# A conditioned adapter on one core: second weight stream in transfers of two tiles, ring of two slots, and an earlier release of held stores

## The chip, the cores and the metric

One core of one Trainium2 chip. The time is the device time of one execution in microseconds (us); the median of several runs counts. The profile is of one execution. Its engines are PE (TensorE, matrix products), DVE (VectorE), ACT (ScalarE) and SP (SyncE), which here only issues transfers. Sixteen DMA engines move the data of all queues. The queue that SP issues on is q1 in the profile, the one that ACT issues on is q10.

## What is computed

```python
dWd = ((h_lang @ Wdd.T + bdd) * 0.1).reshape(B, BN, D)      # B=16, BN=128, D=512
dWu = ((h_lang @ Wdu.T + bdu) * 0.1).reshape(B, D, BN)
down = relu(einsum('bld,bnd->bln', x, Wd + dWd) + bd)       # L=512
return x + einsum('bln,bdn->bld', down, Wu + dWu) + bu
```

For each of 16 batches two weight matrices are made from a condition vector of 128 numbers, then used on that batch's 512 rows. Everything is float32. `Wdd` and `Wdu` have 65536 x 128 numbers each, 33.5 MB; x and the output are 16.8 MB each. So about 102 MB cross between HBM and SBUF.

## The kernel before

**Tiles.** `Wdd` and `Wdu` are cut into 32 tiles of 128 x 2048 numbers (1 MB, 8 KB in each partition), or 16 pairs of tiles. For each pair PE makes 16 records of matmul (8 for each half) into a PSUM buffer `gen_ps` (line 130 for `Wdd`, in `gen_wdd`; line 140 for `Wdu`, in `gen_wdu`). DVE turns the result (line 220) and adds the base weights (line 223), in `weights`. There are two such PSUM buffers, used in turn. x is held whole in SBUF in 8 halves of 2 MB; the last four double as slots of the `Wdd` ring until `Wdd` is used up.

**Order on PE.** First all pairs of `Wdd`; then, as x arrives, the first product for 16 batches (`down`, line 148) with pairs 0 to 3 of `Wdu` between; then four chapters c = 0 to 3 of 128 output columns. In chapter c, four times: one pair of `Wdu` for chapter c + 1 (pairs 4 to 15; chapter 3 has none), then the second product for four batches (`up`, line 159, 8 matmul records). DVE follows in the same order, adding x and bias into x's place (`add_x`, line 239).

**Transfers in.** SP issues, in program order: 16 transfers of `Wdd` (2 MB each, 16 KB runs, line 100), the 8 halves of x (2 MB each, 16 KB runs, line 88), and 32 transfers of `Wdu` (1 MB each, 8 KB runs, line 94, in `load_wdu`). The ring for `Wdu` has `RING = 4` slots of one tile. Tile t may be issued when PE has counted `generated` past tile t - 4; PE counts after each half pair. Tiles 0 to 3 are issued among the last halves of x.

**Transfers out.** ACT issues the stores (line 270, in `store`): 1 MB for each four batches of a chapter, in smaller pieces in chapter 3, each after DVE's `out_ready`. Stores 0 to 4 (chapter 0, and the first of chapter 1) go out as they are ready. Ahead of the sixth there is one more wait, for the last tile of `Wdu` to have landed, so that the other 11 MB of stores are held back until then.

**Ends.** ACT's last instruction waits for all stores to have landed.

Of the kernel before, what the change touches and what calls it, by code (L numbers as in the profile page):

```python
# [6 lines left out]
P = 128  # L7
# [5 lines left out]
NQ = P // QUAD  # L13
BANK = 512
# [3 lines left out]
PAIRS = TILES // 2  # L18
CH_TILES = TILES // DCH
CH_PAIRS = PAIRS // DCH  # L20
RING = 4
SLOTS = 4
GEN_BANKS = 2
MAIN_BANKS = 4
# [3 lines left out]
def build(nc, wdd, wdu, bases, small, x, out):  # L28
# [4 lines left out]
    with ExitStack() as ctx:  # L33
# [9 lines left out]
        neck = sbuf("neck", [P, BATCH, DCH * NECK])  # L43

        wu = sbuf("wu", [P, 2, BATCH, P])
        ring = sbuf("ring", [P, RING, TILE])
        turned = sbuf("turned", [P, 2, 2 * BANK])
        base = sbuf("base", [P, DIM])
        small_sb = sbuf("small_sb", [P, QUAD + 1 + DCH])
# [35 lines left out]
        @block.sync  # L85
        def _(sp):
            def load_x(q, h):
                sp.dma_start(x_half(q, h), x[q, h]).then_inc(x_loaded[q][h], 16)

            def load_wdu(t):  # L90
                if t >= RING:

                    sp.wait_ge(generated, TILES + t - RING + 1)
                sp.dma_start(ring[:, t % RING, :], wdu[t]).then_inc(wdu_loaded[t % RING], 16)

            for p in range(PAIRS):
                if p >= SLOTS:

                    sp.wait_ge(generated, 2 * (p - SLOTS) + 2)
                sp.dma_start(wdd_slot(p % SLOTS), wdd[p]).then_inc(wdd_loaded[p % SLOTS], 16)  # L100
                if p == PAIRS - 3:
                    load_x(0, 0)
            load_x(0, 1)
            for h in range(CP):
                load_x(1, h)
            for s in range(SLOTS):

                sp.wait_ge(generated, TILES - 2 * SLOTS + 2 * s + 2)
                load_x(2 + s // CP, s % CP)
                if s == 1:  # L110
                    load_wdu(0)
                    load_wdu(1)
                if s == 2:
                    load_wdu(2)
                    load_wdu(3)
            for t in range(RING, TILES):
                load_wdu(t)

        @block.tensor
        def _(pe):  # L120
            def refill(p):
                if p >= GEN_BANKS:
                    pe.wait_ge(gen_turned, p - GEN_BANKS + 1)

            def gen_wdd(p):
                refill(p)
                pe.wait_ge(wdd_loaded[p % SLOTS], 16 * (p // SLOTS + 1))
                for h in range(2):
                    for j in range(NQ):
                        last = nc.tensor.matmul(gen_ps[p % GEN_BANKS][QUAD * j:QUAD * j + QUAD, h * BANK:h * BANK + BANK],  # L130
                                                cond_t, wdd_cols(p % SLOTS, h, j), start=True, stop=True)
                    last.then_inc(generated, 1)

            def gen_wdu(m):
                refill(PAIRS + m)
                for h in range(2):
                    t = 2 * m + h
                    pe.wait_ge(wdu_loaded[t % RING], 16 * (t // RING + 1))
                    for j in range(NQ):
                        last = nc.tensor.matmul(gen_ps[m % GEN_BANKS][QUAD * j:QUAD * j + QUAD, h * BANK:h * BANK + BANK],  # L140
                                                cond_t, ring[:, t % RING, j * BANK:(j + 1) * BANK], start=True, stop=True)
                    last.then_inc(generated, 1)

            def down(b, h):
                if h == 0 and b >= MAIN_BANKS:
                    pe.wait_ge(relu_done, b - MAIN_BANKS + 1)
                for c in range(CP * h, CP * h + CP):
                    last = nc.tensor.matmul(main_ps[b % MAIN_BANKS][:, :], neck[:, b, c * NECK:(c + 1) * NECK],  # L148
                                            x_sb[:, b // QB, c, b % QB, :], start=(c == 0), stop=(c == DCH - 1))
                if h == CP - 1:  # L150
                    last.then_inc(down_done, 1)

            def up(c, b):
                u = c * BATCH + b
                if u < MAIN_BANKS:
                    pe.wait_ge(relu_done, BATCH)
                else:
                    pe.wait_ge(out_ready, u - MAIN_BANKS + 1)
                nc.tensor.matmul(main_ps[u % MAIN_BANKS][:, :], wu[:, c % 2, b, :],  # L159
                                 neck[:, b, :], start=True, stop=True).then_inc(up_done, 1)  # L160

            pe.wait_ge(small_loaded, 16)
            for p in range(PAIRS - 1):
                gen_wdd(p)

            pe.wait_ge(x_loaded[0][0], 16)
            pe.wait_ge(weights_ready, PAIRS // 2)
            down(0, 0)
            down(1, 0)
            gen_wdd(PAIRS - 1)  # L170
            down(2, 0)
            down(3, 0)
            pe.wait_ge(weights_ready, PAIRS)
            pe.wait_ge(x_loaded[0][1], 16)
            for b in range(QB):
                down(b, 1)
            for h in range(CP):
                pe.wait_ge(x_loaded[1][h], 16)
                for b in range(QB, 2 * QB):
                    down(b, h)  # L180
            pe.wait_ge(x_loaded[2][0], 16)
            for b in range(2 * QB, 3 * QB):
                down(b, 0)
            gen_wdu(0)
            pe.wait_ge(x_loaded[2][1], 16)
            for b in range(2 * QB, 3 * QB):
                down(b, 1)
            gen_wdu(1)
            pe.wait_ge(x_loaded[3][0], 16)
            for b in range(3 * QB, 4 * QB):  # L190
                down(b, 0)
            gen_wdu(2)
            pe.wait_ge(x_loaded[3][1], 16)
            down(12, 1)
            down(13, 1)
            gen_wdu(3)
            down(14, 1)
            down(15, 1)

            for c in range(DCH):  # L200
                for k in range(CH_PAIRS):
                    if c < DCH - 1:
                        gen_wdu((c + 1) * CH_PAIRS + k)
                    if k == 0:

                        pe.wait_ge(weights_ready, PAIRS + (c + 1) * CH_PAIRS)
                    for b in range(k * QB, k * QB + QB):
                        up(c, b)

        @block.vector  # L210
        def _(dve):
# [4 lines left out]
                dve.wait_ge(base_made, which + 1)  # L216

            def weights(p, dst, col):
                dve.wait_ge(generated, 2 * p + 2)
                nc.vector.transpose(turned[:, p % 2, :], gen_ps[p % GEN_BANKS][:, :]).then_inc(gen_turned, 1)  # L220
                dve.wait_ge(gen_turned, p + 1)
                delta = turned[:, p % 2, :].rearrange("p (q b) -> p b q", b=QUAD)[:, 0:BATCH, :]
                nc.vector.scalar_tensor_tensor(out=dst, in0=delta, scalar=DELTA_SCALE,  # L223
                                               in1=base[:, col:col + 2 * PER].unsqueeze(1)
                                               .to_broadcast([P, BATCH, 2 * PER]),
                                               op0=ALU.mult, op1=ALU.add).then_inc(weights_ready, 1)
# [31 lines left out]
        @block.scalar  # L258
        def _(act):
            act.dma_start(small_sb[:, :], small).then_inc(small_loaded, 16)  # L260
            act.dma_start(wu[:, 1].rearrange("p b n -> p (b n)"), bases).then_inc(bases_loaded, 16)
            act.wait_ge(small_loaded, 16)
            for b in range(BATCH):
                act.wait_ge(down_done, b + 1)
                nc.scalar.activation(neck[:, b, :], main_ps[b % MAIN_BANKS][:, :], ACT.Relu, bias=bd_col)\  # L265
                    .then_inc(relu_done, 1)

            def store(c, q, b, n):
                act.wait_ge(out_ready, c * BATCH + q * QB + b + n)
                act.dma_start(out[c, q, :, b:b + n, :], x_sb[:, q, c, b:b + n, :]).then_inc(out_stored, 16)  # L270

            for c in range(DCH - 1):
                for q in range(QUADS):
                    if c == 1 and q == 1:

                        act.wait_ge(wdu_loaded[RING - 1], 16 * (TILES // RING))
                    store(c, q, 0, QB)
            for q in range(QUADS - 1):
                store(DCH - 1, q, 0, 2)
                store(DCH - 1, q, 2, 2)  # L280
            store(DCH - 1, QUADS - 1, 0, 2)
            store(DCH - 1, QUADS - 1, 2, 1)
            store(DCH - 1, QUADS - 1, 3, 1)
            act.wait_ge(out_stored, 16 * ((DCH - 1) * QUADS + 2 * QUADS + 1))
# [38 lines left out]
```

## Time and profile before

| | |
|---|---|
| median of 3 runs | 255.91 us (255.22 to 256.42) |
| the profiled execution | 255.22 us, its span 253.4 us |
| PE busy | 194.0 us (77% of the span) |
| DVE busy | 118.2 us |
| ACT busy | 12.2 us |
| moved by DMA | 101.84 MB, 402 GB/s over the span |
| SP's queue q1 | 83.89 MB, 8064 packets |
| ACT's queue q10 | 17.85 MB, 3312 packets |

How to read it: the span runs from the first to the last instruction; the execution's own time is 1.8 us longer. Busy shares are means over stages that have different limits, so the views by stretch of time count for more than the totals. A DMA packet in the records is one run of contiguous bytes in one partition (8 or 16 KB here) or one count on a semaphore (16 for each transfer): 24 transfers of 128 runs of 16 KB, 32 of 128 runs of 8 KB, and 56 times 16 counts are the 8064 packets of q1.

### The profile page before, as it was taken

How to read it: one execution, taken by the hardware profiler on the slowest of the kernel's cores; microseconds unless marked ns; L12 is line 12 of the kernel's file. 1: busy time of each engine (PE TensorE's matmuls, PEld its weight loads, DVE VectorE, ACT ScalarE, POOL GpSimd, SP SyncE). 2: the span in 40 equal slices, each digit the busy share in tenths (PEclk: the TensorE clock that was granted, in tenths of full speed). 3: DMA queues.
4: the chain of work that ended last, by engine and by line, in shares of the span. 5: the costliest groups of instructions: out<-in, count | busy, mean ns of one | idle time of the engine just before them, and what ended most of it. 6: DMA issues, size and time to landing. Idle time of an engine off the chain costs nothing.

```text
span 253.4 us, 1834 instructions
## 1 busy us (share of the span) xinstructions
PE 194.0 (77%) x768; PEld 64.1 (25%) x768; DVE 118.2 (47%) x130; ACT 12.2 (5%) x17; POOL 0.2 (0%) x4
## 2 busy tenths in 40 slices
PE   0547474557535499999999999997599999999940
PEld 0001110111100134444343333332133233334410
DVE  0044636343373034000033044996467978999850
ACT  0000000000000001404022022000000000000000
POOL 0000000000000000000000000000000000000000
PEclk9999959768797599999999999999869999999995
DMA  7999999999999999999999699999999999979997
GB/s 247 432 436 416 434 432 419 434 429 416 440 427 424 429 424 432 434 411 434 412 428 397 255 340 365 370 383 425 425 431 429 419 429 416 370 291 419 414 404 299
DMA packets 11383, 101.84 MB, mean 402 GB/s; under 512 B 1392, under 2 KB 1392, under 8 KB 2544
## 3 DMA queue, kind: packets, MB, share of 16 engines
q1 hardware_dynamic: 8064, 83.89, 79.5%
q10 hardware_dynamic: 3312, 17.85, 17.2%
q8 instruction: 6, 0.10, 0.2%
q14 instruction: 1, 0.01, 0.0%
HBM read 84.95 MB, written 16.78 MB: 401 GB/s over the span
## 4 chain that ended last, share of the span: by engine, by line
PE 57%; DMA 38%; DVE 1%; issue 0%; SPq 0%
DMA x_sb<-wdd 28%; PE main_ps L148 22%; PE main_ps L159 18%; DMA ring<-wdu 10%; PE gen_ps L140 10%; PE gen_ps L130 7%; DVE turned L220 0%; DVE x_sb L239 0%; SPq L100 0%
## 5 line engine op out<-in xcount | busy, mean ns | idle before, releaser
L220 DVE STREAM_TRANSPOSE turned<-gen_ps 128x1024 f32<-128x1024 f32 x32 | 40.0, 1250 | 106.0 <-PE gen_ps L140 62.7
L130 PE MATMUL gen_ps<-x_sb,small_sb 128*32 128x512 f32 x256 | 47.2, 874 | 44.3 <-DMA x_sb<-wdd 32.5
L159 PE MATMUL main_ps<-neck,wu 128*128 128x512 f32 x128 | 60.2, 620 | 0.0
L148 PE MATMUL main_ps<-x_sb,neck 128*128 128x512 f32 x128 | 56.6, 598 | 0.0
L239 DVE SCALAR_TENSOR_TENSOR x_sb<-main_ps,small_sb,x_sb 128x512 f32<-128x512 f32 x64 | 44.6, 745 | 2.6 <-PE main_ps L159 1.1
L140 PE MATMUL gen_ps<-ring,small_sb 128*32 128x512 f32 x256 | 32.3, 614 | 5.3 <-DMA ring<-wdu 5.3
L159 PEld LDWEIGHTS main_ps<-neck,wu 128*128 128x128 f32 x128 | 24.1, 196 | 37.1 <-issue 31.4
L148 PEld LDWEIGHTS main_ps<-x_sb,neck 128*128 128x128 f32 x128 | 23.9, 191 | 33.6 <-issue 33.6
L130 PEld LDWEIGHTS gen_ps<-x_sb,small_sb 128*32 128x32 f32 x256 | 9.6, 137 | 80.0 <-issue 46.8
L223 DVE SCALAR_TENSOR_TENSOR wu<-turned,base 128x512 f32<-128x512 f32 x16 | 16.6, 1040 | 0.5
L223 DVE SCALAR_TENSOR_TENSOR neck<-turned,base 128x512 f32<-128x512 f32 x16 | 16.6, 1034 | 0.6
L140 PEld LDWEIGHTS gen_ps<-ring,small_sb 128*32 128x32 f32 x256 | 6.4, 110 | 28.0 <-issue 19.6
L265 ACT ACTIVATE neck<-main_ps,small_sb 128x512 f32<-128x512 f32 x16 | 10.9, 687 | 43.0 <-PE main_ps L148 43.0
L213 DVE SCALAR_TENSOR_TENSOR base<-wu 128x512 f32<-128x512 f32 x2 | 1.4, 692 | 16.4 <-DMA wu<-bases 16.4
L265 ACT ACT_TABLE_LOAD x1 | 1.3, 1283 | 100.6 <-PE main_ps L148 100.6
L314 POOL MEMSET const-bfloat16-1.0<- 128x1 bf16 x1 | 0.1, 102 | 0.0
L314 POOL MEMSET const-uint8-127<- 128x1 uint8 x1 | 0.1, 101 | 0.0
L314 POOL MEMSET const-float32-0.0<- 128x1 f32 x1 | 0.1, 98 | 0.2 <-issue 0.2
L314 POOL MEMSET const-float32-1.0<- 128x1 f32 x1 | 0.1, 98 | 0.0
## 6 DMA issues: line engine op xcount, KB each, us to landing
x_sb<-wdd SPq DMA_DIRECT2D x16, 2048.0 KB, 17.2
ring<-wdu SPq DMA_DIRECT2D x32, 1024.0 KB, 9.1
x_sb<-x SPq DMA_DIRECT2D x8, 2048.0 KB, 34.9
out<-x_sb ACTq DMA_DIRECT2D x12, 1024.0 KB, 9.4
out<-x_sb ACTq DMA_DIRECT2D x7, 512.0 KB, 9.6
wu<-bases ACTq DMA_DIRECT2D x1, 1024.0 KB, 15.2
out<-x_sb ACTq DMA_DIRECT2D x2, 256.0 KB, 8.7
small_sb<-small ACTq DMA_DIRECT2D x1, 18.5 KB, 8.3
```

The lines of the kernel that those rows point to most:

```text
L130: last = nc.tensor.matmul(gen_ps[p % GEN_BANKS][QUAD * j:QUAD * j + QUAD, h * BANK:h * BANK + BANK], cond_t, wdd_cols(p % SLOTS, h, j), st ...
L140: last = nc.tensor.matmul(gen_ps[m % GEN_BANKS][QUAD * j:QUAD * j + QUAD, h * BANK:h * BANK + BANK], cond_t, ring[:, t % RING, j * BANK:(j ...
L148: last = nc.tensor.matmul(main_ps[b % MAIN_BANKS][:, :], neck[:, b, c * NECK:(c + 1) * NECK], x_sb[:, b // QB, c, b % QB, :], start=(c == ...
L159: nc.tensor.matmul(main_ps[u % MAIN_BANKS][:, :], wu[:, c % 2, b, :], neck[:, b, :], start=True, stop=True).then_inc(up_done, 1)
L213: nc.vector.scalar_tensor_tensor(out=base[:, :], in0=raw[:, 2 * which + 1, :], scalar=DELTA_SCALE, in1=raw[:, 2 * which, :], op0=ALU.mult, ...
L220: nc.vector.transpose(turned[:, p % 2, :], gen_ps[p % GEN_BANKS][:, :]).then_inc(gen_turned, 1)
L223: nc.vector.scalar_tensor_tensor(out=dst, in0=delta, scalar=DELTA_SCALE, in1=base[:, col:col + 2 * PER].unsqueeze(1) .to_broadcast([P, BAT ...
L239: nc.vector.scalar_tensor_tensor(out=xo, in0=main_ps[u % MAIN_BANKS][:, :], scalar=small_sb[:, BU + c:BU + c + 1], in1=xo, op0=ALU.add, op ...
L265: nc.scalar.activation(neck[:, b, :], main_ps[b % MAIN_BANKS][:, :], ACT.Relu, bias=bd_col)\
L314: nc = bacc.Bacc("TRN2", target_bir_lowering=False, num_devices=1, dynamic_dma_scratch_size=2048)
```

## The change

`Wdu` is laid out in DRAM in pairs of tiles, like `Wdd`, and loaded in 16 transfers of 2 MB with 16 KB runs. The ring has two slots of 16 KB in each partition in place of four of 8 KB, so it takes the same space. PE waits once for a pair, not once for each half, and counts `generated` once for a pair, after its last matmul; all waits on that count are rewritten to match. Pair m of `Wdu` may be issued when pair m - 2 has been used whole. Pairs 0 and 1 are issued at the places where tiles 0, 1 and 2, 3 were. The wait ahead of the sixth store is for pair 14, the last but one, in place of the last tile.

```diff
-RING = 4
+RING = 2
-        ring = sbuf("ring", [P, RING, TILE])
+        ring = sbuf("ring", [P, RING, 2 * TILE])
-            def load_wdu(t):
-                if t >= RING:
-                    sp.wait_ge(generated, TILES + t - RING + 1)
-                sp.dma_start(ring[:, t % RING, :], wdu[t]).then_inc(wdu_loaded[t % RING], 16)
+            def load_wdu(m):
+                if m >= RING:
+                    sp.wait_ge(generated, PAIRS + m - RING + 1)
+                sp.dma_start(ring[:, m % RING, :], wdu[m]).then_inc(wdu_loaded[m % RING], 16)
...
-                    sp.wait_ge(generated, 2 * (p - SLOTS) + 2)
+                    sp.wait_ge(generated, p - SLOTS + 1)
...
-                sp.wait_ge(generated, TILES - 2 * SLOTS + 2 * s + 2)
+                sp.wait_ge(generated, PAIRS - SLOTS + s + 1)
                 load_x(2 + s // CP, s % CP)
                 if s == 1:
                     load_wdu(0)
+                if s == 2:
                     load_wdu(1)
-                if s == 2:
-                    load_wdu(2)
-                    load_wdu(3)
-            for t in range(RING, TILES):
-                load_wdu(t)
+            for m in range(RING, PAIRS):
+                load_wdu(m)
...
             def gen_wdu(m):
                 refill(PAIRS + m)
+                pe.wait_ge(wdu_loaded[m % RING], 16 * (m // RING + 1))
                 for h in range(2):
-                    t = 2 * m + h
-                    pe.wait_ge(wdu_loaded[t % RING], 16 * (t // RING + 1))
                     for j in range(NQ):
                         last = nc.tensor.matmul(...)
-                    last.then_inc(generated, 1)
+                last.then_inc(generated, 1)
...
             def weights(p, dst, col):
-                dve.wait_ge(generated, 2 * p + 2)
+                dve.wait_ge(generated, p + 1)
...
                     if c == 1 and q == 1:
-                        act.wait_ge(wdu_loaded[RING - 1], 16 * (TILES // RING))
+                        act.wait_ge(wdu_loaded[(PAIRS - 2) % RING], 16 * ((PAIRS - 2) // RING + 1))
                     store(c, q, 0, QB)
```

## Rows read from the trace of the kernel before

**Rows 1.** The page's part 2: GB/s moved, in 40 slices of the span.

```profile
GB/s 247 432 436 416 434 432 419 434 429 416 440 427 424 429 424 432 434 411 434 412 428 397 255 340 365 370 383 425 425 431 429 419 429 416 370 291 419 414 404 299
```

**Rows 2.** Windows: busy time by engine, PE's clock, DMA share and GB/s by stretch.

```profile
core 0: us, PE busy (x) PEld busy (x) DVE busy (x) ACT busy (x) POOL busy (x), PEclk, DMA share, GB/s
40.00:60.00 20.00, 11.71 (x64) 2.46 (x64) 8.67 (x9) 0.00 (x0) 0.00 (x0) 0.74 1.01 430
143.00:147.00 4.00, 4.00 (x22) 1.24 (x21) 0.97 (x1) 0.00 (x0) 0.00 (x0) 1.00 0.32 70
167.00:200.00 33.00, 28.67 (x114) 9.33 (x103) 22.71 (x28) 0.00 (x0) 0.00 (x0) 0.90 1.01 426
200.00:221.00 21.00, 20.01 (x92) 6.37 (x91) 17.60 (x24) 0.00 (x0) 0.00 (x0) 1.00 1.01 421
221.00:224.00 3.00, 3.00 (x8) 1.14 (x6) 2.97 (x4) 0.00 (x0) 0.00 (x0) 1.00 0.17 66
224.00:242.00 18.00, 18.00 (x54) 7.55 (x54) 16.25 (x23) 0.00 (x0) 0.00 (x0) 1.00 1.00 415
```

**Rows 3.** The chain that ended last: start us, length us, what.

```profile
167.96 14.61 DMA ring<-wdu
...
226.24 17.38 PE main_ps L159 x40
```

**Rows 4.** ACT's stores: all issues (first to last start), one issue (timeline), landings.

```profile
L270 ACTq DMA_DIRECT2D out<-x_sb x21: 338/338/1267, 162.0 to 244.4; - x21
...
223.05 0.34 ACTq L270 DMA_DIRECT2D out<-x_sb  x1
...
out<-x_sb ACTq DMA_DIRECT2D x1, 1024.0 KB, 3.9
...
out<-x_sb ACTq DMA_DIRECT2D x2, 256.0 KB, 8.7
```

**Rows 5.** Timeline of SP's queue: single issues of wdu tiles 8, 9, 30, 31.

```profile
145.16 0.33 SPq L94 DMA_DIRECT2D ring<-wdu  x1
...
146.02 0.33 SPq L94 DMA_DIRECT2D ring<-wdu  x1
...
214.47 0.33 SPq L94 DMA_DIRECT2D ring<-wdu  x1
...
215.33 0.33 SPq L94 DMA_DIRECT2D ring<-wdu  x1
```

**Rows 6.** DMA view: us from issue to landing of tiles 8, 30 and 31.

```profile
ring<-wdu SPq DMA_DIRECT2D x1, 1024.0 KB, 4.9
...
ring<-wdu SPq DMA_DIRECT2D x1, 1024.0 KB, 6.1
...
ring<-wdu SPq DMA_DIRECT2D x1, 1024.0 KB, 7.7
```

**Rows 7.** Timeline of PE: start, length, instructions, and idle time before them.

```profile
167.83 3.70 PE L159 MATMUL main_ps<-neck,wu 128*128 128x512 f32 x8
...
174.03 1.07 PE L140 MATMUL gen_ps<-ring,small_sb 128*32 128x512 f32 x8 [1.50 <-DMA ring<-wdu]
...
182.61 1.94 PE L140 MATMUL gen_ps<-ring,small_sb 128*32 128x512 f32 x8 [2.82 <-DMA ring<-wdu]
184.48 5.80 PE L159 MATMUL main_ps<-neck,wu 128*128 128x512 f32 x8
...
224.32 1.92 PE L140 MATMUL gen_ps<-ring,small_sb 128*32 128x512 f32 x16
```

**Rows 8.** DMA view, 9 to 14 us: queue, packets, MB, share; q10 loads `bases`.

```profile
q1 hardware_dynamic: 83, 1.36, 63.4%
q10 hardware_dynamic: 90, 0.74, 34.8%
```

**Rows 9.** DMA view, 169 to 175 us: q1 loads wdu, q10 stores.

```profile
q1 hardware_dynamic: 174, 1.29, 51.0%
q10 hardware_dynamic: 174, 1.29, 51.0%
```

More of the change, by code:

```diff
@@ L131, in gen_wdd @@
                                                 cond_t, wdd_cols(p % SLOTS, h, j), start=True, stop=True)
-                    last.then_inc(generated, 1)
+                last.then_inc(generated, 1)
             def gen_wdu(m):
                 refill(PAIRS + m)
+                pe.wait_ge(wdu_loaded[m % RING], 16 * (m // RING + 1))
                 for h in range(2):
-                    t = 2 * m + h
-                    pe.wait_ge(wdu_loaded[t % RING], 16 * (t // RING + 1))
                     for j in range(NQ):
                         last = nc.tensor.matmul(gen_ps[m % GEN_BANKS][QUAD * j:QUAD * j + QUAD, h * BANK:h * BANK + BANK],
-                                                cond_t, ring[:, t % RING, j * BANK:(j + 1) * BANK], start=True, stop=True)
-                    last.then_inc(generated, 1)
+                                                cond_t, ring[:, m % RING, (h * NQ + j) * BANK:(h * NQ + j + 1) * BANK],
+                                                start=True, stop=True)
+                last.then_inc(generated, 1)
             def down(b, h):
@@ L306 @@
         "wdd": lay(wdd.reshape(PAIRS, 2, COND, TILE).transpose(0, 2, 1, 3).reshape(PAIRS, COND, 2 * TILE)),
-        "wdu": lay(wdu.reshape(TILES, COND, TILE)),
+        "wdu": lay(wdu.reshape(PAIRS, 2, COND, TILE).transpose(0, 2, 1, 3).reshape(PAIRS, COND, 2 * TILE)),
         "bases": lay(np.concatenate([bases[0], bases[1], bases[2], bases[3]], axis=1)),
```

## Prediction

> **What bounds the kernel now.** I read the slices first [rows 1]: 410 to 440 GB/s nearly all the way, with three dents, at the start, around 140 to 165 us and near 222 us. A kernel that moves bytes at one level rate is bound by DMA, except in its dents; so the question for each edit is what it does to the dents. The windows give their size [rows 2]. From 167 to 200 us, where loads and stores run together, the DMA engines are busy all the time at 426 GB/s; from 200 to 221 us loads of `Wdu` alone move at 421; from 224 us on stores alone at 415. Between 221 and 224 us the DMA share is 0.17. From 143 to 147 us it is 0.32.
>
> The chain of waits seems to speak against this: it runs through loads of `Wdu`, for 14.6 us from 168 us on, and in the end through PE until 243.6 us [rows 3]. But what follows on PE's end decides. The last stores are issued at 243.6 and 244.4 us and land 8.7 us later (median of the two), while a 1 MB store issued into an empty queue, at 223.05, landed after 3.9 us [rows 4]. At 415 GB/s that one moved for 2.5 us, so it had 1.4 us of latency; a 256 KB store needs 0.6 us of movement and would land some 2.0 us after issue. The last store therefore stood about 6.7 us behind other stores. So PE may end up to 6.7 us later before it matters, and each us that DMA finishes its work sooner shortens the run, until that slack is used up.
>
> **The release.** The last tile is issued at 215.33 and lands 7.7 us later [rows 5, 6], at 223.0, and ACT issues the sixth store at 223.05 [rows 4]. The hole is the wait for that landing, plus the start of the stores. With the new wait the release comes with pair 14's landing, while pair 15 (2.1 MB, 4.9 us at 430 GB/s) is queued behind it, and there is work to issue: PE is in the last quarter of chapter 2 at 224.32 [rows 7], so six of the held 1 MB stores are ready, 15 us of movement. The hole closes: (1 - 0.17) x 3.0 = **-2.5 us** [rows 2]. It can't be more, since only idle time is saved. Behind ACT's wait stand the 16 held stores and nothing else.
>
> **16 KB runs.** `Wdd` in 16 KB runs moves at 430 GB/s, `Wdu` in 8 KB runs at 421 [rows 2]. Only pairs 7 to 15 count, 18.9 MB: loads before them run into holes (143 to 147 and smaller ones up to 165) and would only lengthen these. 18.9 MB is 44.8 us at 421 and 43.9 at 430, at most -0.9 us. With stores between, 8 KB runs already reach 426, so I take **-0.6**, bounds 0 and -0.9. This trace shows no fixed cost of a transfer in a full queue: 421 GB/s in transfers of 1 MB leaves no room for one. The Trainium skill, page "DMA: Bandwidth & Descriptors", section "Anatomy of one DMA — SWDGE (gpsimd) path", fits a transfer at 2.0 us plus its bytes at 436 GB/s (on a path that this kernel doesn't use); by that nine transfers fewer would give an estimated 18 us in place of 0.6.
>
> **The later release of ring slots.** So far PE frees half a pair after eight matmuls; now the slot is free after 16. Tiles 8 and 9 were issued at 145.16 and 146.02 [rows 5]; pair 4 can be issued at 146.02. DMA is idle at that moment [rows 2], so the stream starts 0.86 us later, and as each following pair is issued at a time set by PE until about 162 us, it stays that much behind until the stores fill the queue: **+0.9 us**, bounds 0 (if the next holes absorb it) and +0.9.
>
> The second place is the end of the stream. Tile 8, issued alone, landed after 4.9 us; tile 30, at 214.47, after 6.1 [rows 5, 6]. So its issue came 1.2 us before the queue would have run dry. Pair 15 is issued where tile 31 was, 0.86 us later, which leaves 0.3 us; DMA running 0.6 us faster from the point above turns it into a hole of 0.3. **+0.3 us**, bounds 0 and 1.1: in the first case the stream is as late as PE, in the other the first 0.9 us late start is made up and PE late by some tenths.
>
> **Sharing with the stores.** Where two queues compete, they alternate run by run: from 169 to 175 us 174 packets each, 1.29 MB each [rows 9]; at 9 to 14 us, with 16 KB runs in q1 against 8 KB in q10, 83 against 90 packets but 1.36 against 0.74 MB [rows 8]. So the wider runs give the loads two thirds of DMA beside a store, not half. A pair then takes 4.9 x 1.5 = 7.35 us beside stores, not 9.8. PE needs 1.92 + 3.70 = 5.6 us for a pair and its `up`s [rows 7], so it waits about 1.8 us at each of pairs 8 to 11, until the five free stores are through at about 203 us. Before, it waited 1.50 and then 2.82 us; after the second wait it ran slower for the next 8 us, 1.94 us for eight matmuls in place of 1.07 and 5.80 for the `up`s in place of 3.70 [rows 7], and lost 3.0 us by that. I put none of this into the sum: both queues have work in this stage, bytes of either kind are moved at 426 GB/s, and which come first doesn't alter when all are through. What it does is to bring PE to pair 12 about as early as before. If that cover were gone (no store waiting while PE is late), each us that PE is late there would be a us of idle DMA.
>
> At the end pair 15 competes with the released stores. Tile 30 landed at 220.6 [rows 5, 6], so tile 29 some 2.5 us before, at 218.1; less the 0.6 of the wider runs, pair 14 lands at about 217.5. Then some 1.9 MB of pair 15 are left, since a landing comes a little behind its bytes. At two thirds of 430 GB/s they take 6.6 us, less if the stores start late: pair 15 lands between 223.5 and 226; PE has used it at 224.32 before. PE ends 0 to 1.7 us later, within the slack of 6.7 less the 1.9 us gained.
>
> **At no cost.** PE waits for a whole pair: where it waits, the second half's matmuls (1.07 us) are no longer hidden by the second half's arrival; only DMA's end counts, see above. Half as many issues at 0.33 us on SP [rows 5], which has nothing else to do. The counts on `generated` ride on matmuls; the waits of DVE, and of SP for `Wdd` and x, are met by the same last matmul of a pair as before. On SP only further loads stand behind a load that waits, in the same order.
>
> **Sum.** -2.5 - 0.6 + 0.9 + 0.3 = **-1.9 us**. The profiled execution took 255.22 us (span 253.4, 1.8 us around it) and would take 253.3. It is the lowest of the three runs; against their median of 255.91 the forecast is **254.0 us**. The terms' bounds give -3.4 and -0.5, or 252.5 to 255.4.
>
> **Rivals.** (1) PE becomes the bound after 203 us. Four waits of 1.8 us lie between 1.50, after which PE kept its clock, and 2.82, after which it fell. If it falls at pair 11, PE loses 3.0 us when stores no longer fill the queue; tile 30's margin of 1.2 us and what the two thirds gave PE (about 0.5) cover some of it, and 1.3 us remain as idle DMA: -0.6, **255.3 us**. For it: both ends of the row that decides are near. Against it: before, PE lost the same 3.0 us at 182 to 190 and the hole didn't come. Chance 0.20.
>
> (2) The loads get no more than half beside stores. Then the 1.9 MB of pair 15 that are left take 8.9 us at 213 GB/s, it lands at 227 with the lag, and PE starts it 3 us late, falls to the lower clock, and loses 3.0 more: it ends 6.1 us late, at 250.5 with 2.0 for the last store behind it, 252.5 instead of 253.1: **255.3 us**. Rows 8 speak against it. Chance 0.06.
>
> (3) **Slower.** Six ready stores crowd the load out. The place is the release; the point is where pair 15 lands later than about 228 us (lateness 3.7 plus 3.0 of clock equals the slack). If the shares are turned round, one third for the load, the 1.9 MB take 13.3 us, pair 15 lands at 231.5, PE is 7.2 + 3.0 late, ends at 254.6, and the last store lands at 256.6 rather than 253.1: +3.5, **259.4 us**. For it: the stores have six transfers queued against one. Against: rows 8 and 9 show that turns, not queue lengths, decide. Chance 0.05.
>
> (4) Each transfer has a fixed cost that two tiles share. Alone, 1 MB took 4.9 us from issue to landing, 2.4 more than its movement at 430 GB/s; nine times that is 22 us, **234 us**. The fit of the Trainium skill named above speaks for it. Against: a DMA share of 1.01 with transfers of 1 MB [rows 2]. Chance 0.01. That the change doesn't do what it says has no place here: slot 0 counts pair 14 as its eighth landing, which is what ACT's wait names.
>
> **How the numbers follow.** Forecast 0.66, rivals 0.20, 0.06, 0.05, 0.01, and 0.02 for a gain beyond the bounds. A measurement of this kernel can tell about 0.5%, 1.3 us, from no change. Of the forecast's span, nearly all lies beyond -1.3; with rival 4 and the rest, faster is 0.68. Rivals 1 and 2 and the weak end of the forecast are same: 0.26. Slower: 0.06. The range takes the terms' bounds and goes up to rivals 1 and 2 with the spread of the runs (0.6): 252.5 to 256.0.
>
> **What would show it.** In the profile after: ACT's sixth store issued at 217 to 218.5 us; no stretch of DMA below 0.9 between 167 and 250 us but at most half a us around 216; the hole from 143 us 0.9 us longer; pair 4 issued at about 146.0; in a window with both queues busy, q1 with about twice the bytes of q10; waits of PE for `Wdu` of 1 to 2 us at four pairs; pair 15 used before 226.5. Wrong it would be if the hole closes and a new one of a like size opens between 203 and 217, if PE's last `up` ends after 249, or if stores start only after pair 15 has landed.

## The result

| | us | ratio to before (95% interval) |
|---|---|---|
| before, median of 13 runs | 255.17 | 1 |
| the change, median of 13 runs (254.17 to 258.04) | 256.58 | 1.0043 [1.0024, 1.0062] |
| the forecast | 254.0 | |

The change makes the kernel slower by 0.43%, about 1.1 us, where 1.9 us less had been forecast. The time lies above the range, 252.5 to 256.0. The ratio is taken from fast runs alone (one of the change's thirteen is not among them) and is not the quotient of the two medians.

The profiled execution of the change is the fastest of its runs: 254.17 us, span 252.4. Its windows, in the columns of [rows 2]:

```profile
143.00:147.00 4.00, 4.00 (x22) 1.39 (x22) 1.75 (x2) 0.00 (x0) 0.00 (x0) 1.00 0.38 86
160.00:167.00 7.00, 7.00 (x40) 2.12 (x32) 6.06 (x8) 0.00 (x0) 0.00 (x0) 1.00 0.99 410
175.00:200.00 25.00, 21.37 (x84) 7.59 (x80) 17.96 (x22) 0.00 (x0) 0.00 (x0) 0.96 1.01 431
200.00:217.00 17.00, 15.07 (x70) 5.10 (x70) 13.37 (x17) 0.00 (x0) 0.00 (x0) 1.00 1.01 391
217.00:224.00 7.00, 7.00 (x29) 2.40 (x27) 6.46 (x9) 0.00 (x0) 0.00 (x0) 1.00 0.91 331
224.00:242.00 18.00, 17.39 (x53) 7.32 (x53) 15.71 (x22) 0.00 (x0) 0.00 (x0) 1.00 1.01 424
```

The hole at 221 to 224 us, 66 GB/s before [rows 2], is gone. In its place the stage ahead of it has become slower: 391 GB/s from 200 to 217 us where there were 421, and 331 in the 7 us after the release. The DMA share says 1.01 at 391 GB/s: some packet records are longer here (the last section has their times) and count as busy all the while, so GB/s is the column to read. Beside stores, from 175 to 200 us, 431 GB/s are moved.

The timeline of the same profile, ACT's sixth store and SP's issue of pair 4:

```profile
217.45 0.34 ACTq L268 DMA_DIRECT2D out<-x_sb  x1
...
145.20 0.33 SPq L94 DMA_DIRECT2D ring<-wdu  x1
```

Its DMA view, us from issue to landing of pairs 4, 13 and 15 (issued at 145.20, 204.31 and 215.29):

```profile
ring<-wdu SPq DMA_DIRECT2D x1, 2048.0 KB, 7.6
...
ring<-wdu SPq DMA_DIRECT2D x1, 2048.0 KB, 7.7
...
ring<-wdu SPq DMA_DIRECT2D x1, 2048.0 KB, 9.5
```

The sixth store leaves at 217.45, not 223.05 [rows 4]. Pair 4, issued into an empty queue, lands after 7.6 us, and pair 13 after 7.7: so by the time its data could move, nothing was left ahead of pair 13 either. Pair 15 moves beside the stores. PE's timeline:

```profile
172.90 2.95 PE L137 MATMUL gen_ps<-ring,small_sb 128*32 128x512 f32 x16 [2.19 <-DMA ring<-wdu]
...
187.53 1.92 PE L137 MATMUL gen_ps<-ring,small_sb 128*32 128x512 f32 x16 [1.76 <-DMA ring<-wdu]
...
194.85 1.92 PE L137 MATMUL gen_ps<-ring,small_sb 128*32 128x512 f32 x16 [1.76 <-DMA ring<-wdu]
...
202.33 1.92 PE L137 MATMUL gen_ps<-ring,small_sb 128*32 128x512 f32 x16 [1.93 <-DMA ring<-wdu]
...
224.95 1.92 PE L137 MATMUL gen_ps<-ring,small_sb 128*32 128x512 f32 x16 [0.61 <-DMA ring<-wdu]
226.80 17.43 PE L157 MATMUL main_ps<-neck,wu 128*128 128x512 f32 x40
```

This execution gained 1.0 us on the profile of before. The windows from 140 to 170 us, before and after, show where:

```profile
140.00:170.00 30.00, 30.00 (x127) 10.42 (x126) 16.41 (x18) 2.75 (x4) 0.00 (x0) 1.00 0.87 338
140.00:170.00 30.00, 30.00 (x127) 10.41 (x126) 17.24 (x19) 2.75 (x4) 0.00 (x0) 1.00 0.91 351
```

13 GB/s more for 30 us are worth an estimated 0.9 us at 425 GB/s, so from 200 us on even this execution gained next to nothing: what the closed hole gave, the slower loads took. The other twelve took 1.7 to 3.9 us more than this one, so one profile can't explain the median; three more executions, each profiled, were slower ones (below).

### The profile page after: what moved, and what is told of

Read it like the earlier page. It is cut to its first block, busy times and chain, and to the rows that moved or that the text cites. A ratio compares the mean times of both kernels' runs of the same rounds, so it can differ in the third digit from the quotient of the medians.

```text
span 252.4 us, 1818 instructions
## 1 busy us (share of the span) xinstructions
PE 192.1 (76%) x768; PEld 64.4 (26%) x768; DVE 118.1 (47%) x130; ACT 12.2 (5%) x17; POOL 0.2 (0%) x4
## 4 chain that ended last, share of the span: by engine, by line
PE 48%; DMA 47%; issue 1%; SPq 0%; DVE 0%
DMA x_sb<-wdd 30%; PE main_ps L146 22%; DMA ring<-wdu 18%; PE main_ps L157 11%; PE gen_ps L137 9%; PE gen_ps L128 6%; SPq L100 0%; DVE x_sb L237 0%
## 5 line engine op out<-in xcount | busy, mean ns | idle before, releaser
L157 PE MATMUL main_ps<-neck,wu 128*128 128x512 f32 x128 | 58.8, 607 | 0.0
L137 PEld LDWEIGHTS gen_ps<-ring,small_sb 128*32 128x32 f32 x256 | 7.3, 110 | 30.1 <-issue 30.1
## 6 DMA issues: line engine op xcount, KB each, us to landing
out<-x_sb ACTq DMA_DIRECT2D x2, 256.0 KB, 6.7
```

## The experiments

Ratios are to the kernel before on the same chip in the same series, with 95% intervals. They need not equal the quotient of the two medians.

**The change again, and its two parts alone.** The release alone is one line on the kernel before; the pairs alone are the change without that line; the late slots alone issue both tiles of a pair when the pair that held their slots has been used.

```diff
 # release alone (on before)
-act.wait_ge(wdu_loaded[RING - 1], 16 * (TILES // RING))
+act.wait_ge(wdu_loaded[(TILES - 3) % RING], 16 * ((TILES - 3) // RING + 1))
 # pairs alone (on the change)
-act.wait_ge(wdu_loaded[(PAIRS - 2) % RING], 16 * ((PAIRS - 2) // RING + 1))
+act.wait_ge(wdu_loaded[(PAIRS - 1) % RING], 16 * ((PAIRS - 1) // RING + 1))
 # late slots alone (on before)
-sp.wait_ge(generated, TILES + t - RING + 1)
+sp.wait_ge(generated, TILES + (t // 2) * 2 - RING + 2)
```

> The changed kernel once more, for a second profile and more times. The profile of the change has a span of 252.4 us, while most of its runs have spans of 254 to 256; something that differs from run to run must cost 2 to 3 us. Theory A (late slots): a pair's ring slot is free a half pair later, so the queue of loads runs dry at each pair once the five free stores are through (about 200 us); the holes of the one profile (205 to 207, 211 to 213, 216 to 218, 220 to 222 us) are there again and longer, 4 to 6 us in sum; ratio to before 1.004 to 1.008. Theory B (crowding): the stores released at pair 14 take DMA from pair 15, PE gets it after 227 us, idles over 2.8 us, falls to the lower clock, and its last product ends after 249 us; holes before 217 as in the first profile (about 3 us).

> The kernel before with the release alone: tiles of 1 MB and a ring of four as before, ACT's wait names tile 29 (the end of pair 14) in place of tile 31. Theory A: the hole of 2.5 us at 221 to 224 closes and nothing opens in its place, since slots come free as before: 252.3 to 253.3 us against 255.2, ratio 0.989 to 0.993. Theory B: two tiles are left beside the stores at half the rate, tile 31 lands at 227 us or later, PE loses 3 us and its clock: ratio 0.998 to 1.015.

> The changed kernel with the release of before: transfers of 2 MB, ring of two, ACT's wait names pair 15. Theory A: the holes of the late slots come on top of the hole at the release: 257.5 to 259.5 us, ratio 1.009 to 1.017. Theory B: the pairs cost nothing or gain some tenths: ratio 0.996 to 1.003.

> The kernel before, 8 KB runs and 1 MB tiles, with one edit: both tiles of a pair are issued only when the pair that held their slots has been used whole, as in the change; PE still starts on the first half when it has landed. Theory A: most of the loss is in this edit: 256.5 to 258 us, ratio 1.005 to 1.011, with DMA holes between 200 and 217 us. Theory B: no change beyond 0.9 us: ratio 0.999 to 1.004. If it is the 2 MB transfer itself (PE waits for all of it, ramp at its start) and not the slot, this kernel shows nothing and the one with pairs alone shows it all.

Measured: the change 257.16 us, 1.0052 [1.0021, 1.0083]; the release alone 253.76, 0.9923 [0.9893, 0.9954]; the pairs alone 259.2, 1.0152 [1.0111, 1.0192]; the late slots alone 255.93, 1.0007 [0.9986, 1.0028]. So the two parts work against each other. The release is worth 0.8% by itself and 1.0% on top of the pairs; the pairs cost 1.5%. Theory B falls with the release alone, and theory A in the form given falls with the late slots: the slot that is given back half a pair later costs little or nothing by itself. The windows of the release alone, up to the release and just after:

```profile
200.00:218.00 18.00, 17.57 (x76) 5.89 (x75) 15.69 (x20) 0.00 (x0) 0.00 (x0) 1.00 1.01 415
218.00:225.00 7.00, 7.00 (x28) 2.25 (x27) 6.46 (x9) 0.00 (x0) 0.00 (x0) 1.00 0.98 376
```

And those of the pairs alone:

```profile
200.00:225.00 25.00, 24.21 (x108) 8.36 (x101) 21.23 (x26) 0.00 (x0) 0.00 (x0) 1.00 0.95 373
225.00:228.00 3.00, 3.00 (x17) 0.99 (x19) 3.00 (x5) 0.00 (x0) 0.00 (x0) 1.00 0.43 169
```

With tiles and the early release the loads keep 415 GB/s to the release, nearly the 421 of before; with pairs they fall to 373, and the hole at the release stands besides. Each of these readings is of one execution.

**What in the pairs costs.** Two steps between the late slots and the pairs: PE waits for both tiles of a pair (on the late slots); one transfer of 2 MB, but with 8 KB runs (on the pairs alone).

```diff
 # both tiles awaited (on late slots)
                 for h in range(2):
                     t = 2 * m + h
                     pe.wait_ge(wdu_loaded[t % RING], 16 * (t // RING + 1))
+                for h in range(2):
+                    t = 2 * m + h
                     for j in range(NQ):
 # 8 KB runs (on pairs alone; wdu in DRAM laid out by tiles again)
-sp.dma_start(ring[:, m % RING, :], wdu[m])
+sp.dma_start(ring[:, m % RING, :].rearrange("p (t n) -> p t n", t=2),
+             wdu[2 * m:2 * m + 2].rearrange("t p n -> p t n"))
```

> The kernel with late slots alone (ratio 1.0007) and one edit more: PE waits for both tiles of a pair before its first matmul; tiles stay 1 MB in 8 KB runs, each with its own transfer. Theory W: this is where the loss is: 257.5 to 259.5 us, ratio 1.009 to 1.017. Theory R: little: 255.5 to 256.5 us, ratio 1.001 to 1.005. If this one is fast and the 2 MB transfer with 8 KB runs is slow, the cause is the single transfer (one landing for 2 MB), which neither theory has.

> The pairs alone (release as before), but with 8 KB runs: one transfer of 2 MB takes two 8 KB runs in each partition; slots, waits and issues are those of the pairs alone, which took 259.2 us (ratio 1.015). Theory R (long runs): runs of 16 KB start slowly whenever the queue has run low (first packets of 1 to 2 us in place of 0.61), let the 16 DMA engines drift apart by 3 to 4 us, and take two thirds of DMA beside stores; with 8 KB runs the loss goes: 255.3 to 256.3 us, ratio 1.000 to 1.004. Theory W (whole pair): PE starts no half before 2 MB have landed, gives the slot back a us later, and the ring of two runs dry: 258 to 259.5 us, ratio 1.011 to 1.017, whatever the runs.

| on the kernel before, release as before | us | ratio |
|---|---|---|
| slots of a pair given back together | 255.93 | 1.0007 [0.9986, 1.0028] |
| and PE waits for both tiles | 256.71 | 1.0055 [1.0035, 1.0076] |
| and one transfer of 2 MB, 8 KB runs | 258.40 | 1.0110 [1.0062, 1.0157] |
| and 16 KB runs: the pairs alone | 259.20 | 1.0152 [1.0111, 1.0192] |

Neither theory wins: each step from the second row on adds some 0.5%. The first and second rows, each against the kernel before of its own series, are apart, and so are the second and fourth; the second and third overlap, and the third and fourth. So PE's wait is shown to cost, and so are the single transfer and its runs together; how the last two share their part is not shown. No single edit carries the whole. What PE's wait and the single transfer have in common is that loads are issued later relative to when their data are needed. That is a theory of its own, depth: what counts is how much is queued ahead of the DMA engines.

**Depth itself.** A ring of three and of five tiles. With three, tile 3 is issued once its slot is free. With five, room came from `turned`, one buffer in place of two, with a wait of DVE for its own last weights, and from a smaller scratch space for DMA (1024 in place of 2048); all else is as in the kernel before.

```diff
-RING = 4
+RING = 3      # and RING = 5
-        turned = sbuf("turned", [P, 2, 2 * BANK])
+        turned = sbuf("turned", [P, 1, 2 * BANK])   # for five
```

> The kernel before with a ring of three tiles of 1 MB in place of four (tile 3 is issued once its slot is free). Theory D (depth): what costs in the change is that less is queued ahead of the DMA engines: each coarser step (slots given back in pairs, PE waiting for the pair, one transfer for it) takes a half to one tile from the queue. Then a tile less in the ring costs at least as much as the pairs did: ratio 1.012 to 1.04 (258 to 265 us), with DMA idle between 200 us and the release. Theory U (units): it is the unit of 2 MB that costs, as such (its start and its landing), and a ring of three small tiles is no worse than 1.005.

> The kernel before with a ring of five tiles (room made by one buffer for the turned tile in place of two, DVE waiting for its own last weights). Theory D: the holes of 143 to 147 and of 208 to 217 get smaller by a tile's time at most: ratio 0.985 to 0.997. Theory U: 0.998 to 1.003. The single buffer is the same for both and should cost DVE under 0.1 us for each of 32 tiles, off the path.

Measured: three tiles 263.52 us, 1.0293 [1.0243, 1.0342]; five tiles 252.81, 0.9879 [0.9846, 0.9912]. Theory U falls. One tile of queue is worth 2.9% downwards and 1.2% upwards, without any change of unit. With three tiles the loads move at 336 GB/s from 200 to 233 us, up to the release, in the one profile there is (of the slowest of its six runs). The windows of five tiles, in the dent at 143 us, in all of the stage around it, and ahead of the release:

```profile
143.00:147.00 4.00, 4.00 (x22) 1.14 (x21) 1.20 (x1) 0.00 (x0) 0.00 (x0) 1.00 0.81 295
140.00:170.00 30.00, 30.00 (x128) 10.41 (x127) 16.73 (x19) 2.75 (x4) 0.00 (x0) 1.00 0.98 370
200.00:219.00 19.00, 18.79 (x87) 6.35 (x84) 16.45 (x20) 0.00 (x0) 0.00 (x0) 1.00 0.98 409
```

With five, the dent from 143 to 147 us, 70 GB/s before [rows 2], moves 295: the fifth slot lets SP issue one more tile while PE is busy with x. From 140 to 170 us 370 GB/s in place of 338 are an estimated 2.3 us, most of the gain. Ahead of the release, where the pairs lose, five tiles move no more than the 421 of before. So the ring of three speaks for depth in that stage; what five tiles gain lies earlier.

**Earlier releases.** The release one pair earlier on the kernel before (tile 27), and two pairs earlier on the change (pair 12); the numbers in ACT's wait are the only edits.

> The kernel before with the held stores released when tile 27 (the end of pair 13) has landed, one pair sooner than in the release alone (0.992). Theory D: DMA has some 0.5 to 1 us of holes left between 208 and the old release, which the stores fill; PE ends 1 to 2 us later, inside its slack: ratio 0.986 to 0.993. The rival of the prediction (stores crowd the loads out and PE becomes the end): 0.996 to 1.01.

> The changed kernel with the stores released at pair 12 in place of pair 14. Theory D: the loads' holes at 205 to 217 us (2 us in the profile of the change) don't matter while stores are queued; they close: 254.5 to 256 us, ratio 0.997 to 1.003 against 1.0045 of the change. If the loss lies ahead of 200 us, or PE is the end: 1.004 or more.

Measured: 256.83 us, 1.0037 [1.0007, 1.0067], and 257.49, 1.0062 [1.0028, 1.0096]. Theory D misses both times. Here the stores do crowd the loads out: on the change, pair 15 landed 11.9 us after its issue, at 232.9. PE's timeline at the end, with the release at tile 27:

```profile
226.08 1.06 PE L140 MATMUL gen_ps<-ring,small_sb 128*32 128x512 f32 x8 [0.73 <-DMA ring<-wdu]
230.89 1.94 PE L140 MATMUL gen_ps<-ring,small_sb 128*32 128x512 f32 x8 [3.75 <-DMA ring<-wdu]
232.76 18.08 PE L159 MATMUL main_ps<-neck,wu 128*128 128x512 f32 x40
```

The DMA view of the last tile, issued at 215.9, and then the windows from the release on:

```profile
ring<-wdu SPq DMA_DIRECT2D x1, 1024.0 KB, 15.0
```

```profile
213.00:222.00 9.00, 8.77 (x44) 2.57 (x43) 7.45 (x11) 0.00 (x0) 0.00 (x0) 1.00 1.00 408
222.00:235.00 13.00, 8.52 (x28) 2.75 (x27) 6.78 (x8) 0.00 (x0) 0.00 (x0) 0.87 1.02 427
235.00:251.00 16.00, 15.84 (x37) 6.65 (x35) 14.28 (x21) 0.00 (x0) 0.00 (x0) 1.00 0.76 309
```

The last tile took 15.0 us to land, not 7.7 [rows 6]; PE started its last pair's second half at 230.9 and ended at 250.9. Until 235 us DMA is full, as the theory said, but then the stores wait for PE, 309 GB/s from 235 to 251 us. So the third rival of the prediction exists; in the kernel with tiles its point lies between the release at pair 13 and at pair 14.

**The runs' length, the change once more, and the two gains together.**

> The change with 8 KB runs: one transfer of 2 MB takes two runs of 8 KB in each partition, all else as in the change. If long runs start slowly and that matters: 0.3 to 0.5% faster than the change (ratio to before 0.999 to 1.003). If their higher rate and their two thirds beside stores pay: 0.3 to 1% slower (1.008 to 1.015), since pair 15 gets only half of DMA after the release. If runs don't matter: within 0.2% of the change.

> The changed kernel a third time, beside the same with 8 KB runs. Ratio to before 1.003 to 1.008. If this profile is from the slower half (span over 255): theory D says more DMA idle between 200 us and the release than the 2 us of the first profile, with the release after 219; crowding says pair 15 lands after 227 us with the release still before 219.

> The ring of five tiles of 1 MB (0.988 alone) together with the release at tile 29 (0.992 alone). Theory D: the ring closes dents ahead of the release, the release closes the one behind it, so they add: ratio 0.978 to 0.983, 250 to 251.5 us. If the release only gave what the deeper ring gives as well: 0.986 to 0.990.

Measured: the change 256.58 us, 1.0060 [1.0033, 1.0087]; the same with 8 KB runs 255.82, 1.0020 [1.0001, 1.0040]. The intervals overlap by a little; the longer runs rather cost 0.4% here, as they seemed to in the last step of the ladder, but neither comparison alone shows it. Five tiles with the release at tile 29: 250.57, **0.9803 [0.9781, 0.9825]**, faster than both kernels and than either edit alone (0.9879 and 0.9923): the gains add. Its windows show no dent after 200 us:

```profile
200.00:215.00 15.00, 15.00 (x70) 4.99 (x69) 13.40 (x18) 0.00 (x0) 0.00 (x0) 1.00 1.01 423
215.00:224.00 9.00, 9.00 (x39) 3.09 (x41) 8.42 (x11) 0.00 (x0) 0.00 (x0) 1.00 1.01 422
224.00:242.00 18.00, 18.00 (x55) 7.64 (x44) 16.18 (x23) 0.00 (x0) 0.00 (x0) 1.00 1.01 423
```

**Slower executions of the change.** The change three times more, one execution each. Two explanations were open: phase (the stream of `Wdu` starts later) and the stage from 200 us on.

> The change, one look. In its three profiles pair 2 was issued at 127.4, 128.1 and 128.0 us, and the spans were 252.4, 253.8 and 253.1. Phase: a slower execution (span over 254.5) issues pair 2 later than 128.8. In the stage: it issues pair 2 at 127.5 to 128.5 and has 1.5 us or more of further DMA idle time between 200 us and the last load's landing.

> The change, a second look. Phase: if the span is over 254.5, pair 2 is issued later than 128.8 us. In the stage: pair 2 at 127.5 to 128.5, and 1.5 us or more of further DMA idle time between 200 us and the last load's landing.

> The change, a third look. Phase: if the span is over 254.5, pair 2 is issued later than 128.8 us. In the stage: pair 2 at 127.5 to 128.5, and 1.5 us or more of further DMA idle time between 200 us and the last load's landing.

Measured: 256.92, 256.46 and 258.71 us, spans 255.1, 254.7 and 256.9. Pair 2 was issued at 127.8, 127.9 and 129.0. So the phase explains a part of the third and nothing of the first two. For the stage: from 200 us to the last load's landing 376 GB/s were moved in the first profile, and 368, 366 and 359 in these three; against 425 GB/s that is an estimated 0.9, 1.0 and 1.8 us more of lost time. Only the third reaches the 1.5 us that were expected; the rest of their 2.3 to 4.5 us lies ahead of 200 us and behind the last landing, in pieces of 1 us or less, and is not explained. The first of the three, timeline: SP's issues of pairs 13 to 15 and PE's matmuls for pairs 13 and 15:

```profile
205.48 0.33 SPq L94 DMA_DIRECT2D ring<-wdu  x1
...
210.98 0.33 SPq L94 DMA_DIRECT2D ring<-wdu  x1
...
217.46 0.33 SPq L94 DMA_DIRECT2D ring<-wdu  x1
...
215.49 1.92 PE L137 MATMUL gen_ps<-ring,small_sb 128*32 128x512 f32 x16 [0.94 <-DMA ring<-wdu]
...
228.31 1.92 PE L137 MATMUL gen_ps<-ring,small_sb 128*32 128x512 f32 x16 [1.78 <-DMA ring<-wdu]
230.16 17.43 PE L157 MATMUL main_ps<-neck,wu 128*128 128x512 f32 x40
```

The DMA view of these three issues, us to landing, and the window ahead of the release, for the first and then for the third of the three:

```profile
ring<-wdu SPq DMA_DIRECT2D x1, 2048.0 KB, 9.9
...
ring<-wdu SPq DMA_DIRECT2D x1, 2048.0 KB, 9.7
...
ring<-wdu SPq DMA_DIRECT2D x1, 2048.0 KB, 10.7
```

```profile
200.00:220.00 20.00, 17.93 (x76) 6.29 (x75) 16.12 (x21) 0.00 (x0) 0.00 (x0) 1.00 0.94 359
...
200.00:222.00 22.00, 19.91 (x87) 7.00 (x80) 17.36 (x21) 0.00 (x0) 0.00 (x0) 1.00 0.93 352
```

Pair 13 is issued 1.2 us later than in the first profile (205.48 against 204.31). Then pairs 13 and 14 take 9.9 and 9.7 us from issue to landing in place of 7.7 and 7.6, the loads move at 359 GB/s in place of 391, and PE begins its last pair 3.4 us later. Where those 2 us go is in the single counts that a landing consists of: each transfer counts 16 times on its semaphore, read here as once for each of the 16 DMA engines. From the trace, us from the first to the last of the 16 (the first profile is that of the result, the second and third are those of the two repeats above, and single 1 to 3 are the three executions here):

```
                     pair: 11    12    13    14    15    span  pair 2 issued
first profile              1.71  1.71  0.68  0.64  1.13  252.4  127.4
third profile              1.79  1.84  0.96  0.74  1.13  253.1  128.0
second profile             2.14  2.15  2.27  1.93  2.70  253.8  128.1
single 2                   2.01  2.08  2.93  2.55  2.73  254.7  127.9
single 1                   2.00  2.01  3.07  3.21  3.33  255.1  127.8
single 3                   2.43  2.48  3.38  3.22  3.11  256.9  129.0
before, tiles 23 to 31     1.65 to 1.81 at each           253.4
```

The last counts trail: in single 1 fifteen of pair 13's counts come within 0.85 us and the last one 2.2 us later, in single 3 two trail. Before, the lag is 1.65 to 1.81 us at each tile from 201 us to the end, and nothing comes of it, since PE waits for none of the last tiles. With a ring of two pairs PE can use a pair only after its last count, and only then comes the issue that the engines that are done would need. The six spans stand in the order of the spread at pair 13 and at pair 14. That is an order in six executions, not an experiment: which engines trail, why, and why more in some executions, was not settled. The pairs alone speak against it as the only cause: their profile, span 257.1, has 1.17 and 0.78 us at these two pairs.

## Why the prediction was wrong

**The release** was right: 2.5 us were expected from it, and alone it gave 0.77% of 255.24, 2.0 us, with an interval of 1.2 to 2.7. If something is missing, it may lie in the start of the stores beside the last loads (376 GB/s from 218 to 225 us in the release alone, an estimated 0.8 us). Pair 15 landed at 224.8 in the profile after, inside the 223.5 to 226 foreseen, and PE's last `up` ended at 244.2, 0.6 us later than before. In the three slower executions it landed at 228.2, 227.7 and 229.9 and PE ended at 247.6, 247.1 and 249.4, the last beyond the 249 that the prediction had named as a sign of being wrong.

**Sharing** was right too. The DMA view from 172.5 to 177.5 us of the profile after, as [rows 8, 9]:

```profile
q1 hardware_dynamic: 91, 1.49, 69.5%
q10 hardware_dynamic: 83, 0.68, 32.1%
```

Wider runs get two thirds, and PE's waits at pairs 7 and 9 to 11 are 1.76 to 2.19 us, with 1.8 foreseen at pairs 8 to 11.

**The later release of ring slots** is the step that failed, together with the sentence that PE's wait for a whole pair costs nothing. They were booked at +0.9 and +0.3 us, and at nothing; with the 16 KB runs at -0.6 the pairs came to +0.6. The pairs alone cost 259.2 - 255.24, 4.0 us. By the ladder the later release by itself costs 0.2 us (interval -0.4 to +0.7), less than was booked. The first cost that is clear of the noise comes with PE's wait, 1.2 us, the term put at nothing; the single transfer and its runs bring the rest.

Of the two places, the first (+0.9 at 145 us) didn't show: from 140 to 170 us 338 GB/s were moved before, and 343 to 351 in the six profiles of the change. The second (+0.3, bound 1.1) is where the time went: against the 421 GB/s of before, the loads from 200 us on lose an estimated 1.2 us in the first profile (391 for 17 us), 2.9 in single 1 (359 for 20 us) and 3.6 in single 3 (352 for 22 us).

The step looked at each issue for itself, against the queue that before had left at that moment, 1.2 us at tile 30. That margin was misread. The first of tile 30's 16 counts came 4.4 us after its issue, and tile 8's, into an empty queue, 4.6 us after. What made tile 30 land 1.2 us later is the lag of its last counts, 1.7 us in place of 0.3: the other engines had next to nothing queued even before. The step also didn't ask what a round through the ring takes: from issue to landing 7.7 us, then 1.9 for PE, 9.6 in all for two slots, so 4.8 for a pair against PE's 5.5. That leaves 0.7 us for a pair, or 1.4 for a round. A landing that comes 2 us later (9.8 for pairs 13 and 14 of single 1) takes all of it: (9.8 + 1.9) / 2 = 5.9, and PE waits. With tiles the ring holds the same bytes, but a slot is back after half as much movement.

**DMA as a store of work** was, as far as the runs show it, the error beneath. The prediction argued that it doesn't matter in which order bytes move as long as some are queued. That holds beside the stores (431 GB/s from 175 to 200 us). From 200 us to the release only loads are queued, and there it was a margin of tenths of a us that carried the argument.

**16 KB runs** were booked at -0.6 us. Their higher rate is there where queues are full (428 to 431 GB/s from 175 to 200 us in the six profiles of the change, 426 before and 424 in the change with 8 KB runs), but the change with 8 KB runs was 0.8 us faster, not slower: no gain shows, and whether they cost is left open by the overlap. That half as many transfers save a fixed cost each (fourth rival) is in no run: they never gained.

Pairs 4, 13 and 14 of the first profile took 7.6 to 7.7 us, 2.7 or 2.8 more than the 4.9 of their movement: a transfer that finds the queue empty has such a latency, and with two slots it stands in every round. The Trainium skill's fit, in the page "DMA: Bandwidth & Descriptors", section "Anatomy of one DMA — SWDGE (gpsimd) path", has 2.0 us for it, on another path. The 18 us that the prediction estimated from it for nine transfers fewer did not come.

**The first rival** had the place, 203 us to the release, and its 255.3 us is nearer than the forecast. Its cause was another: from 150 us on PE's clock fell once in each profile of the change, between 173 and 181 us (a granted clock of 0.66 to 0.69 from 175 to 180 us in the five later ones), and not again while PE had work: 1.00 from 200 to 242 us. Rivals 2 and 3 didn't occur in the first profile; with an earlier release the third did.

## What to carry over

The size of a ring in bytes is not its depth: when slots become larger and fewer, work out the time of one round (issue to landing, the consumer, the next issue) over the number of slots, and compare it with the consumer's pace, leaving a margin for the last counts of a landing. Here five slots of 1 MB beat four by 1.2%, three lost 2.9%, and two of 2 MB, with the wait for a whole pair and the longer runs, lost 1.5%. A hold on stores pays until the hole behind it would open, and not longer: given up one pair sooner it gained 0.8%, two pairs sooner it cost 0.4%.

## What the runs showed of the hardware

- A transfer has landed with the last of its 16 counts. Between the first and the last lay 0.6 to 3.4 us for pairs 11 to 15 of the change, up to some 70% of the 4.9 us that their data need. Before, a lag of 1.65 to 1.81 us stood at nine tiles in a row, from 201 to 223 us, which fits one engine that stays behind; which one was not seen.
- The DMA share doesn't show a queue that has run low: 1.01 beside 391 GB/s. In the packet records of the profile after, 16 KB packets at such a start take 0.8 to 1.6 us in place of 0.61.
- Executions of one kernel spread differently: 254.2 to 258.0 us for the change and 254.7 to 256.4 for before in the same series, 261.9 to 266.3 for three tiles, 249.7 to 250.8 for five tiles with the release. That a shallow queue is the reason is not shown: in a later series before itself spread from 254.1 to 258.0.
